# Attention on eight cores: the rotary products and the probabilities are summed by accumulating transposes

### Which function is being tuned?

```python
q, k, v = h @ Wq, h @ Wk, h @ Wv            # h: 1024 features; 32 query heads, 8 key heads of 128
qs, ks = softmax(q, -1), softmax(k, -1)     # over the 128 features
gs = log_sigmoid(k) / 16
o_lin = gla_scan(qs, ks, v, gs)             # S = S*exp(g) + k v^T ; o = q S
rope = lambda x: x * cos + rotate_half(x) * sin
p = softmax(mask(rope(q) @ rope(k).T / sqrt(128)), -1)
o = (0.5 * (p @ v) + 0.5 * o_lin).astype(bfloat16) @ Wo
```

### What was edited?

The two rotary products of queries and of keys are kept apart, in two buffers each, and no longer added on VectorE. The transpose of the first product opens a PSUM accumulation and that of the second closes it. The linear weights are masked in place in PSUM, and the transposes of the probabilities accumulate onto them in that part of the bank. ScalarE copies the result to SBUF, behind its copies of the transposed queries, where VectorE had added. The weight remainders that were slotted in behind VectorE's add now follow its remainder of the transposed queries.

```diff
@@ -573,31 +573,31 @@
-    eG, KR, KD = (W.take(2, TILES, DH) for _ in range(3))
-    kt1, kt2 = (W.take(TILES, 2, DH // 2) for _ in range(2))
+    eG, KD = (W.take(2, TILES, DH) for _ in range(2))
+    KR1, KR2 = (W.take(2, TILES, 2, DH // 2) for _ in range(2))
...
-    E, QR, QD = (W.take(2, GRP, DH) for _ in range(3))
-    t1, t2 = (W.take(GRP, 2, DH // 2) for _ in range(2))
+    E, QD = (W.take(2, GRP, DH) for _ in range(2))
+    QR1, QR2 = (W.take(2, GRP, 2, DH // 2) for _ in range(2))
...
-    Lm, Es, PR = (W.take(2, 4, POS) for _ in range(3))
+    Es, PR = (W.take(2, 4, POS) for _ in range(2))
...
-    SC, PTP = bank[6][:, 0:4 * POS].rearrange("p (j t) -> p j t", j=4), bank[6][:, 0:H2 * P]
-    LT = bank[6][:, 4 * POS:].rearrange("p (h t) -> p h t", h=GRP)
+    SC, LPT = bank[6][:, 0:4 * POS].rearrange("p (j t) -> p j t", j=4), bank[6][:, 4 * POS:]
+    LT = LPT.rearrange("p (h t) -> p h t", h=GRP)
...
@@ -659,19 +659,24 @@
             if g + 1 < KVH:
                 kv(g + 1, 0)
 
+        def summed(out, x, y):
+
+            for i, part in enumerate((x, y)):
+                mm(out, part.rearrange("p x d -> p (x d)"), ident[:], is_transpose=True, start=(i == 0), stop=(i == 1), skip_group_check=True)
+
         def transposes(n, p):
             g, t = n // TILES, n % TILES
-            pe.wait_ge(q_roped, n + 1)
+            pe.wait_ge(q_read, n + 1)
             pe.wait_ge(q_decayed, n + 1)
             pe.wait_ge(k_roped, g + 1)
             pe.wait_ge(k_decayed, g + 1)
             positive(pe, qt_copied, 2 * n)
             positive(pe, kt_copied, n)
             positive(pe, qt_low, n)
-            nc.tensor.transpose(KRP, KR[:, g % 2, t, :], ident[:])
+            summed(KRP, KR1[:, g % 2, t], KR2[:, g % 2, t])
             nc.tensor.transpose(KDP, KD[:, g % 2, t, :], ident[:]).then_inc(kt_done, 1)
             for h in range(GRP):
-                nc.tensor.transpose(TQ[:, h, :], QR[:, p, h, :], ident[:])
+                summed(TQ[:, h, :], QR1[:, p, h], QR2[:, p, h])
             for h in range(GRP):
                 last = nc.tensor.transpose(TE[:, h, :], QD[:, p, h, :], ident[:])
             last.then_inc(t_done, 1)
@@ -723,7 +728,8 @@
 
             pe.wait_ge(p_ready, n + 1)
             for hp in range(H2):
-                last = nc.tensor.transpose(PTP[:, hp * P:(hp + 1) * P], PR[:, p, 2 * hp:2 * hp + 2, :].rearrange("p b t -> p (b t)"), ident[:])
+                last = mm(LPT[:, hp * P:(hp + 1) * P], PR[:, p, 2 * hp:2 * hp + 2, :].rearrange("p b t -> p (b t)"), ident[:],
+                          is_transpose=True, start=False, stop=True, skip_group_check=True)
             last.then_inc(pt_done, 1)
 
         def values(n, p, b, done):
@@ -805,6 +811,11 @@
             a(eG[:, g % 2], G, ACT.Exp)
             a(eGn, G, ACT.Exp, scale=-1.0).then_inc(eG_done, 1)
 
+        def pt_copy(n, p):
+            act.wait_ge(pt_done, n + 1)
+            positive(act, o_done, n - 1)
+            a(PT[:, p, :], LPT, ACT.Copy).then_inc(pt_copied, 1)
+
         def o_copy(n, p):
             act.wait_ge(o_done, n + 1)
             g, t = n // TILES, n % TILES
@@ -814,9 +825,9 @@
                 last = a(dst, OP[:, :, :, x * HJ:(x + 1) * HJ], ACT.Copy, scale=0.5)
             last.then_inc(o_copied, 1)
 
-        run([("qe", 1), ("se", 2), ("kvc", None), ("kg", None), ("o", 3), ("tc", 1), ("ke", None), ("d", None)],
-            [("qe", 1), ("se", 2), ("o", 3), ("tc", 1)],
-            {"kvc": kv_copy, "kg": gates, "ke": k_exp, "d": decays, "qe": q_exp, "tc": t_copy, "se": s_exp, "o": o_copy}, beside)
+        run([("qe", 1), ("se", 2), ("kvc", None), ("kg", None), ("o", 3), ("tc", 1), ("ptc", 2), ("ke", None), ("d", None)],
+            [("qe", 1), ("se", 2), ("o", 3), ("tc", 1), ("ptc", 2)],
+            {"ptc": pt_copy, "kvc": kv_copy, "kg": gates, "ke": k_exp, "d": decays, "qe": q_exp, "tc": t_copy, "se": s_exp, "o": o_copy}, beside)
 
     def vector(dve, beside):
         v = nc.vector
@@ -836,13 +847,9 @@
             q4 = QP[p][:].rearrange("p (h x d) -> p h x d", h=GRP, x=2)
             dims = [P, GRP, 2, DH // 2]
             dve.wait_ge(qexp_done, n + 1)
-            positive(dve, q_roped, n)
-            v.tensor_tensor(t1[:], q4, rope_tab(cos, dims), ALU.mult)
-            v.tensor_tensor(t2[:, :, ::-1, :], q4, rope_tab(sines, dims), ALU.mult).then_inc(q_read, 1)
-            dve.wait_ge(q_read, n + 1)
             positive(dve, t_done, n - 1)
-            v.tensor_tensor(QR[:, p].rearrange("p h d -> p (h d)"), t1[:].rearrange("p h x d -> p (h x d)"),
-                            t2[:].rearrange("p h x d -> p (h x d)"), ALU.add).then_inc(q_roped, 1)
+            v.tensor_tensor(QR1[:, p], q4, rope_tab(cos, dims), ALU.mult)
+            v.tensor_tensor(QR2[:, p, :, ::-1, :], q4, rope_tab(sines, dims), ALU.mult).then_inc(q_read, 1)
 
         def q_decay(n, p):
             g, t = n // TILES, n % TILES
@@ -857,8 +864,7 @@
 
         def s_soft(n, p):
             dve.wait_ge(sc_done, n + 1)
-            positive(dve, pt_copied, n - 1)
-            v.scalar_tensor_tensor(Lm[:, p], LT, BIG, masks[:, 1, :].unsqueeze(1).broadcast_to([P, GRP, POS]), ALU.min, ALU.mult)
+            v.scalar_tensor_tensor(LT, LT, BIG, masks[:, 1, :].unsqueeze(1).broadcast_to([P, GRP, POS]), ALU.min, ALU.mult)
             positive(dve, sexp_done, n - 1)
             v.tensor_reduce(snb[:, p, :], SC, X, ALU.max, negate=True).then_inc(smax_ready, 1)
 
@@ -876,13 +882,9 @@
             dve.wait_ge(kv_copied, g + 1)
             positive(dve, kexp_done, g)
             v.tensor_reduce(knb, Kg, X, ALU.max, negate=True).then_inc(kmax_ready, 1)
-            positive(dve, k_roped, g)
-            v.tensor_tensor(kt1[:], k4, rope_tab(cos, dims), ALU.mult)
-            v.tensor_tensor(kt2[:, :, ::-1, :], k4, rope_tab(sines, dims), ALU.mult).then_inc(k_terms, 1)
-            dve.wait_ge(k_terms, g + 1)
             positive(dve, t_done, TILES * (g - 1))
-            v.tensor_tensor(KR[:, g % 2].rearrange("p t d -> p (t d)"), kt1[:].rearrange("p t x d -> p (t x d)"),
-                            kt2[:].rearrange("p t x d -> p (t x d)"), ALU.add).then_inc(k_roped, 1)
+            v.tensor_tensor(KR1[:, g % 2], k4, rope_tab(cos, dims), ALU.mult)
+            v.tensor_tensor(KR2[:, g % 2, :, ::-1, :], k4, rope_tab(sines, dims), ALU.mult).then_inc(k_roped, 1)
             dve.wait_ge(kln_done, g + 1)
             positive(dve, G_done, g)
             v.scalar_tensor_tensor(gate, Kg, 0.0, kx, ALU.min, ALU.subtract).then_inc(gate_ready, 1)
@@ -906,17 +908,11 @@
                 last = v.scalar_tensor_tensor(KD[:, g % 2, t, :], Ek[:, t, :], krs[:, t:t + 1], eGn[:, t, :], ALU.mult, ALU.mult)
             last.then_inc(k_decayed, 1)
 
-        def pt_add(n, p):
-
-            dve.wait_ge(pt_done, n + 1)
-            positive(dve, o_done, n - 1)
-            v.tensor_tensor(PT[:, p, :], PTP, Lm[:, p].rearrange("p h t -> p (h t)"), ALU.add).then_inc(pt_copied, 1)
-
         dve.wait_ge(m.consts_in, 48)
-        run([("qm", 1), ("ss", 2), ("qr", 1), ("qd", 1), ("sp", 2), ("kr", None), ("ktl", 1), ("qtl", 1), ("pta", 2)],
-            [("qm", 1), ("ss", 2), ("qr", 1), ("kd", None), ("qd", 1), ("sp", 2), ("ktl", 1), ("qtl", 1), ("pta", 2)],
+        run([("qm", 1), ("ss", 2), ("qr", 1), ("qd", 1), ("sp", 2), ("kr", None), ("ktl", 1), ("qtl", 1)],
+            [("qm", 1), ("ss", 2), ("qr", 1), ("kd", None), ("qd", 1), ("sp", 2), ("ktl", 1), ("qtl", 1)],
             {"kr": k_rope, "kd": k_decay, "qm": q_max, "qr": q_rope, "qd": q_decay, "ktl": k_tlow, "qtl": q_tlow, "ss": s_soft,
-             "sp": s_prob, "pta": pt_add}, beside)
+             "sp": s_prob}, beside)
 
     return dict(tensor=tensor, scalar=scalar, vector=vector, constants_low=constants_low)
 
@@ -1175,10 +1171,10 @@
             end = GROUP_END[g + 1] - PAIRS if g + 1 < KVH else len(PIECES)
             aux = list(range(w + PAIRS, end))
             highs.update({(n, "qe"): [w], (n, "tc"): [w + 1], (n, "d"): [w + 2], (n + 1, "qe"): [w + 3], (n + 1, "tc"): aux})
-            lows.update({(n, "sp"): [w], (n, "pta"): [w + 1], (n + 1, "ss"): [w + 2], (n + 1, "sp"): [w + 3],
-                         (n + 1, "pta"): aux[:1], (n + 2, "ss"): aux[1:]})
+            lows.update({(n, "sp"): [w], (n, "qtl"): [w + 1], (n + 1, "ss"): [w + 2], (n + 1, "sp"): [w + 3],
+                         (n + 1, "qtl"): aux[:1], (n + 2, "ss"): aux[1:]})
         wo_highs = {(STEPS - 2, "d"): [0], (STEPS - 1, "qe"): [1], (STEPS - 1, "tc"): [2], (STEPS, "qe"): [3], (STEPS, "o"): [4], (STEPS, "tc"): [5]}
-        wo_lows = {(STEPS - 1, "ss"): [0], (STEPS - 1, "pta"): [1], (STEPS, "ss"): [2], (STEPS, "pta"): [3], (STEPS + 1, "pta"): [4, 5]}
+        wo_lows = {(STEPS - 1, "ss"): [0], (STEPS - 1, "qtl"): [1], (STEPS, "ss"): [2], (STEPS, "qtl"): [3], (STEPS + 1, "qtl"): [4, 5]}
 
         block = ctx.enter_context(nc.Block())
```

(4 more changed lines are left out.)

### What does the profiler show before the change?

How to read it: one execution, slowest core, us unless ns; L and a number is a source line. 1 busy time by engine, 2 the same in 40 slices (tenths; PEclk the granted TensorE clock), 3 DMA queues, 4 the chain that set the end, 5 groups by cost and what they waited for, 6 DMA issues and landing times.

```text
span 375.5 us, 5801 instructions; the slowest of 8 cores (371.7 to 375.5 us)
## 1 busy us (share of the span) xinstructions
PE 304.5 (81%) x2005; PEld 182.7 (49%) x2030; DVE 291.9 (78%) x512; ACT 221.2 (59%) x547; POOL 46.3 (12%) x31
## 2 busy tenths in 40 slices
PE   0034336997988989989989899899669999999896
PEld 0033336645646637556466375565325444445452
DVE  6999975467989989899899888874885747756631
ACT  5615906384876878778869757756756255612100
POOL 6475791000000000000000000000000000002200
PEclk9999955798999999999999999999959999999999
DMA  7900064115545646437357520071362599500011
GB/s 146 300 1 3 0 180 157 61 56 168 169 122 164 220 140 178 165 109 248 118 160 244 187 85 2 0 258 79 113 225 98 165 296 330 230 2 2 0 50 64
DMA packets 10252, 49.70 MB, mean 132 GB/s; under 512 B 1520, under 2 KB 2160, under 8 KB 8176
## 3 DMA queue, kind: packets, MB, share of 16 engines
q1 hardware_dynamic: 10080, 49.29, 41.2%
q10 hardware_dynamic: 144, 0.04, 0.1%
HBM read 48.28 MB, written 1.05 MB: 131 GB/s over the span
## 4 chain that ended last, share of the span: by engine, by line
PE 44%; DVE 25%; issue 12%; ACT 9%; DMA 3%; DVEq 0%; ACTq 0%; SPq 0%
PE bank L969 9%; PE bank L639 6%; PE bank L641 6%; PE bank L640 5%; ACT group L499 4%; DMA work<-in_wo 3%; PE bank L730 3%; DVE group L560 2%; DVE work L855 2%; DVE work L840 2%; PE bank L676 2%; PE bank L674 2%; DVE work L841 2%; DVE base_parts L294 2%; DVE work L289 2%
## 5 line engine op out<-in xcount | busy, mean ns | idle before, releaser
L639 PE MATMUL bank<-group,x_high 128*128 128x256 f16 (+1 forms) x256 | 84.8, 331 | 0.7 <-DVE x_low L452 0.7
L641 PE MATMUL bank<-group,x_low 128*128 128x256 f16 (+1 forms) x256 | 84.5, 330 | 0.8
L640 PE MATMUL bank<-group,x_high 128*128 128x256 bf16 (+1 forms) x241 | 78.9, 327 | 0.0
L969 PE MATMUL bank<-group,oT 128*128 128x512 f16 (+1 forms) x249 | 58.2, 386 | 4.4 <-DVE work L841 3.4
L509 DVE TENSOR_TENSOR group<-stage,group 128x1536 bf16<-128x1536 f32 x28 | 49.1, 1755 | 10.3 <-ACT group L499 10.1
L220 PE MATMUL bank<-base_parts,work 64*64 64x64 f32 x256 | 14.7, 312 | 40.6 <-DVE base_parts L300 40.6
L499 ACT ACTIVATE group<-stage 128x1536 f16<-128x1536 f32 x32 | 47.4, 1490 | 0.0
L969 PEld LDWEIGHTS bank<-group,oT 128*128 128x128 bf16 x256 | 24.7, 99 | 35.5 <-DVE work L841 4.3
L1064 POOL TENSOR_TENSOR h_rows<-h_rows,bias 128x1024 f32<-128x1024 f32 x2 | 4.7, 2355 | 286.9 <-DVE work L1059 286.9
L639 PEld LDWEIGHTS bank<-group,x_high 128*128 128x128 f16 x256 | 25.5, 100 | 21.1 <-issue 7.8
L560 DVE TENSOR_TENSOR group<-stage,group 128x2048 bf16<-128x2048 f32 x12 | 27.4, 2288 | 10.2 <-ACT group L555 10.2
(11 more groups left out here) (180 smaller groups left out, 576.3 us busy)
## 6 DMA issues: line engine op xcount, KB each, us to landing
stage<-in_wqkv SPq DMA_DIRECT2D x32, 768.0 KB, 5.0
stage<-in_wo SPq DMA_DIRECT2D x12, 1024.0 KB, 8.0
stage<-in_base SPq DMA_DIRECT2D x8, 512.0 KB, 3.3
work<-in_wo SPq DMA_DIRECT2D x4, 1024.0 KB, 14.3
out_rows<-h_rows SPq DMA_DIRECT2D x4, 256.0 KB, 2.3
stage<-in_ag SPq DMA_DIRECT2D x1, 544.0 KB, 3.7
bias<-in_base_b SPq DMA_DIRECT2D x1, 512.0 KB, 12.1
stage<-in_lb SPq DMA_DIRECT2D x1, 512.0 KB, 3.2
```

What stands on the lines that cost most here:

```text
L639: mm(out, xh[:, c, tok], wv[0], start=(c == 0), stop=False, skip_group_check=True)
L640: mm(out, xh[:, c, tok], wv[1], start=False, stop=False, skip_group_check=True)
L641: last = mm(out, xl[:, c, tok], wv[0], start=False, stop=(c == KC - 1), skip_group_check=True)
L969: last = nc.tensor.matmul(Y[t][y][:], m.oT[:, t, head, :], w, start=(head == 0 and part == 0), stop=(head == HEADS - 1 and part == 1))
```

### How long did it take before?

| what | before |
|---|---|
| time, median of 3 runs | 377.74 us (375.21 to 377.76) |
| span of the profiled execution, slowest core | 375.5 us |
| spans of the eight cores | 371.7 to 375.5 us |
| granted TensorE clock, mean of each core | 0.939 to 0.982 |
| TensorE busy over the span | 304.5 us, 81% |
| VectorE busy over the span | 291.9 us, 78% |
| ScalarE busy over the span | 221.2 us, 59% |
| TensorE busy in 130 to 180 us | 47.26 of 50 us |
| VectorE busy in 130 to 180 us | 47.03 of 50 us |
| ScalarE busy in 130 to 180 us | 39.39 of 50 us |
| granted clock in 130 to 180 us | 1.00 |

### Did it help?

The edit cost 1.7% of the run time.

| what | before | after |
|---|---|---|
| median | 377.75 us | 383.33 us (383.17 to 384.75, 4 runs) |
| ratio to before | | 1.0168, 95% interval 1.0137 to 1.0199 |
| span of the profiled execution | 375.5 us | 381.4 us |
| spans of the eight cores | 371.7 to 375.5 us | 378.2 to 381.4 us |
| VectorE busy over the span | 291.9 us | 273.4 us |

The kernel became slower by 5.6 us. Runs that fell far from the others in a slower state of the chip (one of before at 394.80 us, one of an experiment at 415.83 us) are left out of the ratios. VectorE gave up 18.5 us of work, and what that bought is less than what the change cost elsewhere.

What follows compares the result with a forecast made beforehand. TensorE and VectorE, both about 94% busy, were taken to leave little room, their steps tied in a loop. About +7 us for six steady groups less 2 us in ramp and tail made net +5 us: 382.5 us, between 376.5 and 388.

Steps and rivals of the forecast that it cites:

- TensorE has no hole for the extra transposes: Steady head groups: five more transposes a step at 0.115 us each, 0.57 us a step, +1.15 us a group.
- Only the rotary sum on VectorE lies ahead of a wait of TensorE: Odd steps: of TensorE's 1.21 us wait before the transposes, about 0.7 us goes in each group.
- The copy in the even step: Even steps: ScalarE's estimated 0.4 us copy behind the weight copy ends near 156.05, so scores start 0.4 us later.
- The copy in odd steps with two auxiliary pieces: Odd steps with two pieces: copy and later transposes add about 0.8 us of waiting, in perhaps half of the groups.
- The sum for a group: Steady groups: +1.15 +0.4 +0.4 -0.7, that is +1.2 us a group, +7 us for about six.
- Ramp and tail: Start and end of the kernel: VectorE sets the pace more often; its shorter steps give back an estimated 2 us.
- The way to the other side: Freed VectorE time closes TensorE's waits, copy finds a gap, ramp and tail gain 3 us: about 372.5 us; over 1% faster: 0.14.

Runs made afterwards that it cites:

- the rotary half: Against the kernel before, only the rotary products are transposed separately; probabilities are still added on VectorE and weight remainders stay where they were; 378.89 us, ratio 1.004.

### Why was the prediction right?

The main cause of the measured slowdown is ScalarE's copy of the probabilities standing behind the weight copies: TensorE's next score masks wait for it. With the copy moved ahead of those weight copies and everything else kept, the kernel took 378.92 us instead of 383.33 us, so 4.4 of the 5.6 us are this place in the order. The rest is the rotary half, where added transposes cost more than VectorE's saved work gives back: alone it took 378.89 us against 377.46 us of before beside it, 1.4 us more. The transposes themselves are a large price that is mostly given back: with the transposes of the second product left out, the changed kernel took 375.67 us, 7.7 us less.

The prediction was 382.5 us, between 376.5 and 388, most likely slower; the time was 383.33 us. Its account of the steady groups held, in mechanism and roughly in size. Its account of the start and the end did not, and the closeness of the total is in part luck. Step by step:

- TensorE has no hole for the extra transposes, 0.115 us each, 1.15 us for a head group of two steps. Right; 0.108 us each, 1.08 us. It rested on the distance of their starts. Their recorded durations are 272 to 274 ns each and overlap. In the Trainium skill, "TensorE: Matmul & The Clock Gate", Part 4, a 128x128 transpose (bf16) in a kernel is put at about 275 ns. The trace agrees with that as the duration of one record, here in fp32; ten records of 272 to 274 ns end to end would have made 2.7 us a group, and with ten transposes left out the group became 1.08 us shorter. Accumulating two transposes cost no more than two separate ones.
- Only the rotary sum on VectorE lies ahead of a wait of TensorE, so 0.7 us of 1.21 us goes. Right: the wait became 0.47 us, and from the score masks to the odd step's transposes it took 8.99 us instead of 9.71 us. Of the other savings on VectorE, 5.5 us in 100 us became more waiting for ScalarE.
- The copy in the even step delays the scores by 0.4 us. Mis-sized: 0.17 us. The forecast counted from the load of the masks at 155.72 us, but their matmul started at 155.81 us. It also put the copy behind the recorded end of the weight copy, but the copy began 1.37 us after the start of that 1.49 us record (155.20 to 156.57). The Trainium skill, "Perfetto Trace Analysis", section "Optimizing Scalar/DVE Operations", says that the half of an instruction's access time in which its write is acknowledged overlaps with the next instruction; the trace agrees in that ScalarE's records from 155.20 to 157.22 us each begin 0.11 to 0.13 us before the one ahead of them ends.
- The copy in odd steps with two auxiliary pieces (weights of the later dense layer, rounded by ScalarE in 2.00 us) costs 0.8 us in half of the groups. Nearly right: 0.66 us, in four of six.
- The sum for a group, +1.2 us on average and 7 us for six. The four groups with two pieces took +1.22 us, the others +0.55 and +0.37; six groups made +5.8 us.
- Ramp and tail give back 2 us, because VectorE sets the pace there and its steps get shorter. This step failed: they cost more. On the slowest cores the first group gave back 0.7 us. (On the five cores that were granted the full clock there it gave back 2.4 us, but the slowest core is not one of them.) In the drain, from the last group to the last score masks, the kernel lost 2.1 us (seven cores of before took 26.9 us for it, the cores of after 28.9 to 29.9 us). VectorE did set the pace, and its shorter step gave back 0.7 us ahead of the odd transposes. Then the copy took more than that. TensorE has no projections left to fill a wait, ScalarE's order puts a 1.91 us output weight piece ahead of the copy, and the masks waited 3.03 us where they had waited 1.53 us for VectorE's add; with the copy first they waited 1.24 us. In the last step the granted clock is partly at its lower level of 1.2 GHz, and on the slowest core the five extra transposes cost 1.07 us instead of 0.54 us. With the copy first this stretch still lost 1.1 us, and with the rotary half alone 1.3 us.

The total came out near because misses lean against each other. The groups cost 1.2 us less than forecast. The first group and the drain together cost 1.4 us, 3.4 us more than forecast. Against that stand two differences between single executions that the change did not make. The output projection took 0.8 us less, because the slowest core of before had waited for the load of an output weight; five other cores of before took as long as after. The first group began 0.5 us earlier, where the eight cores of before alone lie 3.0 us apart. Together this makes the 5.9 us between the two profiled spans; the timed medians differ by 5.6 us. The way to the other side, that freed VectorE time closes all of TensorE's waits, did not come: 0.47 us ahead of the odd transposes stayed. They wait for VectorE's decayed queries, and VectorE had worked on these and what stands ahead of them without a hole since it had waited 1.22 us for a weight piece from ScalarE.

### What carries over to other kernels?

When a small operation moves to another engine, ask what stands ahead of it in that engine's order and who waits for its result; its own 0.39 us mattered less than the 1.5 to 2 us of weight copies in front of it. An addition folded into TensorE is priced by the distance of matmul starts. It pays only if TensorE waits for the relieved engine at that spot, and by more than this price: here 0.72 us of waiting went and 1.08 us of transposes came, in each group. Price the drain of a pipeline by itself: the same order of work that costs 0.2 to 0.7 us of waiting in a steady step cost 1.8 us (3.03 against 1.24 us) where the filling work had run out.

### What did the runs show of the hardware?

Pairs of 128x128 fp32 transposes that accumulate into one PSUM region follow each other as fast as transposes into regions of their own: eight of them took 0.88 us (166.35 to 167.23) at full clock, 0.11 us each, and 0.21 us each where the clock was at its lower level (285.67 to 287.37 us). A VectorE operation with its output in PSUM instead of SBUF, both reading PSUM (128x256, fp32), took 428 instead of 420 ns. Each of the eight cores can be granted another clock in the same stretch of one execution: the first group of the kernel after took 24.2 us on five cores at full clock and 25.8 us on three at 0.93, so two kernels are better compared on a stretch that is alike on all cores.
